# Masking the keys of three heads in one VectorE instruction, with q and k laid out by pair

### What is the reference?

```python
h = layernorm(x, norm1_g, norm1_b)                 # then cut into windows of N = 64 tokens
qkv = (hw @ qkv_w + qkv_b).reshape(Bw, N, 3, HEADS, HD)
q, k, v = ...                                      # (Bw, HEADS, N, HD)
attn = jnp.einsum('bhnd,bhmd->bhnm', q * SCALE, k)
attn = jax.nn.softmax(attn + bias[None], axis=-1)
out = jnp.einsum('bhnm,bhmd->bhnd', attn, v)       # heads joined, windows put back
x = shortcut + (out @ proj_w + proj_b)
h2 = layernorm(x, norm2_g, norm2_b)
mlp = jax.nn.gelu(h2 @ fc1_w + fc1_b, approximate=False) @ fc2_w + fc2_b
return x + mlp
```

### What was edited?

`mask_k` made three `tensor_scalar` instructions of 128x256, each with one head's column of `k_mask` as a per-partition scalar. It now makes one `tensor_tensor` of 128x768, whose second source is `k_mask` broadcast over units and tokens. To let one access pattern cover it, `qk_t` and `k_blocks` are laid out with the pair outside and b inside; ScalarE's copies out of PSUM and the operands of the scores matmuls follow that layout, with the same instructions and sizes.

```diff
-        qk_t = sb("qk_t", [128, 2, 2, 2, UNITS, TOK])
-        k_blocks = sb("k_blocks", [128, 2, 2, UNITS, HEADS, TOK])
+        qk_t = sb("qk_t", [128, 2, 2, 2, 2, 2 * TOK])
+        k_blocks = sb("k_blocks", [128, 2, 2, 2, 2, HEADS, TOK])
...
                             mm = pe.matmul(scores_ps[TOK * b:TOK * b + TOK, a, at:at + HEADS * TOK],
-                                           qk_t[rows, part, b, 0, u, :],
-                                           k_blocks[rows, part, b, u, :, :].rearrange("p h t -> p (h t)"),
+                                           qk_t[rows, part, 0, pair, b, TOK * e:TOK * e + TOK],
+                                           k_blocks[rows, part, pair, b, e, :, :].rearrange("p h t -> p (h t)"),
                                            start=True, stop=True)
...
-                act.activation(qk_t[:, part % 2, :, :, :, :].rearrange("p b m u t -> p b (m u t)"), pair_ps[:, :, :],
-                               ACT.Copy).then_inc(qk_ok, 1)
+                act.activation(qk_t[:, part % 2, :, :, :, :].rearrange("p m r b t -> p b (m r) t"),
+                               pair_ps[:, :, :].rearrange("p b (mr t) -> p b mr t", t=2 * TOK), ACT.Copy).then_inc(qk_ok, 1)
...
             def mask_k(p, ready, count):
                 part, pair = divmod(p % PAIRS, 2)
-                units = slice(2 * pair, 2 * pair + 2)
 
                 wait(dve, ready, count)
-                for h in range(HEADS):
-                    ins = dve.tensor_scalar(k_blocks[:, part, :, units, h, :], qk_t[:, part, :, 1, units, :],
-                                            k_mask[:, h:h + 1], None, ALU.mult)
-                ins.then_inc(k_ok, 1)
+                dve.tensor_tensor(k_blocks[:, part, pair, :, :, :, :].rearrange("p b e h t -> p (b e) h t"),
+                                  broadcast(qk_t[:, part, 1, pair, :, :].rearrange("p b (e t) -> p (b e) t", e=2),
+                                            2, HEADS),
+                                  broadcast(broadcast(k_mask, 1, 4), 3, TOK), ALU.mult).then_inc(k_ok, 1)
```

More of the change, by code:

```diff
@@ L534, in scores @@
                 for e in range(2):
-                    u = 2 * pair + e
                     at = HEADS * TOK * e
@@ L863, in _ @@
             act.wait_ge(first_qk_mm, 1)
-            act.activation(qk_t[:, 0, :, :, 0:2, :].rearrange("p b m u t -> p b m (u t)"),
+            act.activation(qk_t[:, 0, :, 0, :, :].rearrange("p m b t -> p b m t"),
                            qk_of(probs_t_ps)[:, :, :, 0:2 * TOK], ACT.Copy).then_inc(first_qk_ok, 1)
             act.wait_ge(qk_mm, 1)
-            act.activation(qk_t[:, 0, :, :, 2:UNITS, :].rearrange("p b m u t -> p b m (u t)"),
+            act.activation(qk_t[:, 0, :, 1, :, :].rearrange("p m b t -> p b m t"),
                            qk_of(pair_ps)[:, :, :, 2 * TOK:UNITS * TOK], ACT.Copy).then_inc(qk_ok, 1)
```

### Where does the old version spend its time?

How to read it: one execution, slowest core, us unless ns; L and a number is a source line. 1 busy time by engine, 2 the same in 40 slices (tenths; PEclk the granted TensorE clock), 3 DMA queues, 4 the chain that set the end, 5 groups by cost and what they waited for, 6 DMA issues and landing times.

```text
span 155.2 us, 4137 instructions; the slowest of 8 cores (147.6 to 155.2 us)
## 1 busy us (share of the span) xinstructions
PE 118.6 (76%) x1682; PEld 93.7 (60%) x1682; DVE 118.4 (76%) x301; ACT 80.9 (52%) x145; POOL 83.7 (54%) x128
## 2 busy tenths in 40 slices
PE   6565965972996974976694996589939979959992
PEld 3144644852685853765673685469737958848881
DVE  5884599999879999989998989996350399726541
ACT  3136274372088544467552386823297358838840
POOL 5347064357586259675369474379886222990000
PEclk9965598699699999999998799955685899999999
DMA  5899000000000000000000000000000001310113
GB/s 118 191 343 334 19 0 0 0 4 0 0 6 0 6 0 0 4 0 6 0 0 4 0 4 0 4 0 0 0 0 4 0 15 42 101 51 4 51 55 101
DMA packets 3346, 5.70 MB, mean 37 GB/s; under 512 B 256, under 2 KB 2688, under 8 KB 3200
## 3 DMA queue, kind: packets, MB, share of 16 engines
q1 hardware_dynamic: 3328, 5.45, 11.7%
HBM read 3.88 MB, written 1.57 MB: 35 GB/s over the span
## 4 chain that ended last, share of the span: by engine, by line
DVE 49%; PE 33%; issue 7%; ACT 4%; POOL 3%; DMA 2%; SPq 0%; DVEq 0%; POOLq 0%; ACTq 0%
DVE k_blocks L1032 21%; DVE biased L1041 8%; PE scores_ps L540 6%; DVE row_top L1046 6%; DVE stats L945 5%; PE probs_t_ps L617 4%; PE scores_ps L608 3%; PE probs_t_ps L554 3%; DVE tokens_both L1070 3%; PE pair_ps L516 2%; PE pair_ps L592 2%; DMA x_in<-x_front 2%; PE scores_ps L602 2%; PE mixed_ps L570 2%; PE single_ps L585 2%
## 5 line engine op out<-in xcount | busy, mean ns | idle before, releaser
L461 POOL TENSOR_TENSOR lowered<-biased,row_top 128x768 f32<-128x768 f32 x16 | 24.1, 1507 | 29.3 <-DVE row_top L1046 29.3
L1032 DVE TENSOR_SCALAR k_blocks<-qk_t,first_weights 128x256 f32<-128x256 f32 x48 | 36.8, 820 | 2.4 <-ACT qk_t L864 2.4
L540 PE MATMUL scores_ps<-k_blocks,qk_t 64*64 64x192 f32 x256 | 16.1, 373 | 22.1 <-DVE k_blocks L1032 22.1
L790 ACT ACTIVATE probs_t<-probs_t_ps 128x384 f32<-128x384 f32 x32 | 14.2, 489 | 27.0 <-PE probs_t_ps L554 26.6
L540 PEld LDWEIGHTS scores_ps<-k_blocks,qk_t 64*64 64x64 f32 x256 | 9.1, 145 | 24.8 <-DVE k_blocks L1032 24.1
L816 ACT ACTIVATE probs<-lowered 128x768 f32<-128x768 f32 x16 | 13.5, 845 | 13.3 <-POOL lowered L461 13.3
L395 POOL TENSOR_TENSOR rstd<-small,minus_half 128x8 f32<-128x8 f32 x12 | 20.0, 1675 | 0.0
L1070 DVE TENSOR_TENSOR tokens_both<-pair_ps,tokens_both 64x512 fp32r<-64x512 f32 x16 | 11.0, 689 | 10.2 <-ACT tokens_both L826 10.0
L1041 DVE TENSOR_TENSOR biased<-scores_ps,other_weights 128x768 f32<-128x768 f32 x16 | 15.3, 954 | 4.2 <-PE scores_ps L540 4.2
L1046 DVE TENSOR_REDUCE row_top<-biased 128x12 f32<-128x768 f32 x16 | 15.3, 954 | 0.6
L554 PE MATMUL probs_t_ps<-first_weights,probs 128*128 128x128 f32 x96 | 15.4, 302 | 0.0
(11 more groups left out here) (101 smaller groups left out, 216.4 us busy)
## 6 DMA issues: line engine op xcount, KB each, us to landing
x<-x_back SPq DMA_DIRECT2D x1, 1536.0 KB, 12.1
out<-x SPq DMA_DIRECT2D x8, 192.0 KB, 2.0
x_in<-x_front SPq DMA_DIRECT2D x3, 384.0 KB, 8.2
other_weights<-other SPq DMA_DIRECT2D x1, 472.0 KB, 7.4
x_in<-x_front SPq DMA_DIRECT2D x2, 192.0 KB, 2.9
first_weights<-first SPq DMA_DIRECT2D x1, 241.5 KB, 5.2
```

Source lines behind the costliest of these rows:

```text
L461: pool.tensor_tensor(lowered[:, p % 2, :, :], biased[:, p % 2, :, :], broadcast(row_top[:, p % 2, :], 2, TOK), ALU.subtract).then_inc(lowe ...
L540: mm = pe.matmul(scores_ps[TOK * b:TOK * b + TOK, a, at:at + HEADS * TOK], qk_t[rows, part, b, 0, u, :], k_blocks[rows, part, b, u, :, :]. ...
L790: act.activation(turned_probs_out(e), turned_probs(e), ACT.Copy).then_inc(probs_t_ok, 1)
L1032: ins = dve.tensor_scalar(k_blocks[:, part, :, units, h, :], qk_t[:, part, :, 1, units, :], k_mask[:, h:h + 1], None, ALU.mult)
```

### What were the times without the change?

| what | value |
|---|---|
| median of 3 runs | 157.14 us (155.09 to 157.79) |
| profiled execution | 156.99 us, span of its slowest core 155.2 us |
| spans of the eight cores | 147.6 to 155.2 us |
| busy: TensorE, VectorE, ScalarE, GpSimd | 118.6, 118.4, 80.9, 83.7 us |
| chain that ended last, VectorE and TensorE | 49% and 33% of the span |
| masking (L1032), 48 instructions | 36.8 us busy, 21% of the chain |
| granted TensorE clock of core 0 | 0.879 |

### What did the forecast say?

VectorE was taken to bound the kernel between about 13 and 104 us, its masking delaying TensorE. Saving 0.75 us in 15 pairs, about 11 us, with the 51 us MLP stretch unchanged, gave 146 us, range 142 to 151.

### Faster or slower?

New time over old: 0.866, so faster.

The changed kernel takes 135.05 us in the median of four runs (134.78 to 135.8), against 157.46 us for the kernel before: a ratio of 0.866, 95% interval 0.855 to 0.877. Executions of these kernels fall into a fast and a slow state, and a ratio here compares fast executions alone, so it can differ a little from the quotient of the two medians.

What follows compares the result with a forecast made beforehand.

Steps and rivals of the forecast that it cites:

- The cause: VectorE's masks: three instructions take 2.66 us waiting for GpSimd's memory port; one starting first saves 1.1 to 1.7 us each.
- The mask's new price: VectorE's mask as one two-source instruction of 768 columns: it gets the port before GpSimd's subtraction and ends after 0.97 us.
- The way to the other side: Masks in most pairs: wait for GpSimd's current instruction, then its 1.51 us subtraction; about 157 us, no separate chance given.
- The first step that failed: The 15 pairs: each falls from about 5.9 to about 5.1 us, 0.75 us less, about 11 us in all.
- The wait for late probabilities: TensorE in each pair: probabilities come 0.8 us later, so this wait takes over and part of the gain is lost.
- The second step that failed: The MLP stretch of 51 us behind the pairs: it has no masks and stays the same.

### Why was the forecast right in kind and half in size?

**The cause, as forecast.** The forecast said that the masks (the VectorE instructions that write k for the three heads of a pair) were long because they waited for a memory port held by GpSimd, and that one long instruction would get the port first and keep it. This is the main cause of the result. In the kernel before, GpSimd's subtraction is released by the same row maxima as the three masks; it starts 0.17 us after the first, and the second then lasts about 1.57 us instead of 0.34. In 6 of 15 masks the third was held as well, 0.91 us instead of 0.34, by a centring or a scaling that GpSimd ran right behind the subtraction; the forecast put the whole length down to the subtraction. With the three short instructions kept and GpSimd's subtraction held back until they were done, the kernel took 137.06 us, against 156.99 us without the hold and 135.05 us for the changed kernel. The wait is the cost, and who goes first decides it. The new layout alone was worth nothing (156.99 us, against 157.5 for the kernel before beside it), and the two-source form cut in three made it 162.53 us.

The Trainium skill, in "SBUF — State Buffer", section "SBUF: two separate sides", says that VectorE and GpSimd share one pair of ports under an exclusive lock which the first to start holds for its whole instruction, two SBUF inputs on VectorE included if GpSimd's instruction reads SBUF. The traces agree for the subtraction: the new mask takes 0.95 us where nothing stands before it, while the subtraction beside it grows from 1.51 to 2.12 us. They do not agree for GpSimd's inverse root, beside which the mask was not held (last section), and there the measurement decides.

**The mask's new price, as forecast.** 0.97 us was taken from another two-source addition of 768 columns; measured is a mean of 1.00 us over 16. The subtraction was to end about 0.8 us later; it takes 0.6 us longer where it is released by the maxima, and 0.48 us in the mean (1.51 to 1.98 us).

**The way to the other side** was that the mask would mostly find GpSimd in the middle of an instruction and then wait for the subtraction too. On the slowest core it did find GpSimd so in 7 of the 15 masks behind row maxima, but it never waited for the subtraction: two masks of 16 took 1.30 us and two about 1.02; the rest took 0.95 or 0.96. One of the longest:

```profile
50.69 1.30 DVE L1029 TENSOR_TENSOR k_blocks<-qk_t,first_weights 128x768 f32<-128x768 f32 x1
```

```profile
50.34 0.83 POOL L317 TENSOR_TENSOR centred<-x_in,small 128x384 f32<-128x384 f32 x1
51.13 2.19 POOL L461 TENSOR_TENSOR lowered<-biased,row_top 128x768 f32<-128x768 f32 x1
```

It waited for the rest of the centring (0.35 us over its usual 0.95), and when that ended, the mask went ahead of the subtraction behind it: the subtraction took 2.19 us.

**The first step that failed** is the new length of a pair, put at 5.1 us: 4.5 us of TensorE's work, and above it a wait for probabilities that come late. This was to bring 0.75 us in each of 15 pairs, 11 us. Measured between the first and the last row maxima, a pair went from 5.67 us (5.9 had been assumed) to 4.60 us on the slowest core: 1.07 us each, 16.1 us in all. On six of the eight cores it went to 4.45 us, 18.2 us in all. The two cores at 4.60 us had granted clocks of 0.86 between 16 and 41 us, the other six 0.94 to 0.98. Two windows of eight pairs show it (columns: from, to, length, busy of TensorE, its loads, VectorE, ScalarE, GpSimd, clock), before:

```profile
41.07:86.54 45.47, 34.80 (x596) 27.98 (x592) 42.78 (x92) 24.76 (x44) 28.66 (x36) 0.95 0.01 2
```

and after:

```profile
35.60:71.60 36.00, 34.01 (x600) 27.23 (x592) 32.34 (x76) 24.51 (x44) 31.80 (x36) 0.98 0.01 3
```

VectorE's work fell by 1.31 us a pair (10.44 / 8), and the pair itself by 1.18 us (9.47 / 8): nearly all of the saving stayed, where the forecast kept 0.75 us. TensorE's work was 4.35 us a pair before, not 4.5, and the estimate then laid 0.6 us of new waiting on top. The wait for late probabilities did appear, but with only 3.5 us over the whole kernel, since in the timeline TensorE has the next scores and a projection or a turning to do while the subtraction and the exponential run. In these eight pairs TensorE is busy for 94% of the time, VectorE for 90% and GpSimd for 88%. With a matmul of 1.07 us added to every pair the changed kernel took 144.40 us and a pair 4.98 us, 0.53 us more than on six cores without it, so TensorE was near its limit but not at it. Which wait sets the pair of 4.45 us was not settled.

**The second step that failed** is that the stretch behind the pairs, 51 us, has no masks and so stays. From the start of the last row maxima to the end, the slowest core went from 52.0 to 47.8 us. The instructions there are the same; the granted clock is not. On the slowest core of the kernel before, the granted TensorE clock fell to a mean of 0.61 over 16 us behind the last pair (most of it at 1.2 GHz, the lower of the two levels), and TensorE had paused ahead of nearly every scores matmul until then. The fastest core of the same execution ran that window at 0.99, and from its last row maxima to its end took 46.4 us, although it had paused as often. So the pauses alone don't say which core is hit. Two of eight cores were (52.0 and 52.1 us), and two of the kernel with the new layout alone (52.1 and 52.0 us); the other six cores before took 46.3 to 47.8 us, and on them the forecast of no change holds. After the change every core took 47.3 to 47.8 us, and a like window of the slowest (85 to 101 us) shows 0.89:

```profile
85.00:101.00 16.00, 12.48 (x155) 10.00 (x154) 8.29 (x28) 10.62 (x20) 15.34 (x23) 0.89 0.00 1
```

The control is the kernel before with one throwaway matmul in each pause: its masks were as slow as ever, its pairs took 85.3 us in place of 85.1, and yet it was 3.7 us faster than the kernel before (153.81 us), 3.4 us of it behind the pairs of the slowest core. It took away the two cores with 52 us, while the mean span of the eight stayed (150.6 and 150.4 us). The time is that of the slowest of eight cores, so this counts in full: fastest core against fastest core the change saves 16.9 us (147.6 to 130.7), in the mean of the eight 19.0 us (150.6 to 131.6), slowest against slowest 22.4. What decides which core gets the low clock stays open.

**What was left out of the sum** is the first 18 us. Between these two cores it shrank by 2.1 us: the very first mask, which waits for ScalarE and not for the row maxima, took 0.96 us in place of 1.91, and the first scores ran at a better clock. The cores of one kernel differ among themselves by as much (first maxima at 15.99 to 18.22 us before, 15.88 to 18.08 after; first mask 0.88 us on core 4 before, 1.38 us on core 0 after), and the mean of the eight moved by 0.8 us. How much of this term is due to the change stays open.

### What carries over to other kernels?

When several short VectorE instructions in a row have a fast and a very slow member, look at what GpSimd starts at the same moment. The cost here was a wait for its whole instruction, and it was removed by one instruction that starts first and leaves no gap, or by one semaphore that holds GpSimd back, as long as GpSimd's own result has slack. A forecast that takes back part of such a saving for a new wait should look for work that the waiting engine can do meanwhile; here the wait was laid on top of TensorE's work and hardly came. When a change closes pauses of TensorE, look also at what the slowest core loses to its lower clock in stretches that the change does not touch: compare it with the other cores of the same execution for its size. That part shows in the slowest core's time and hardly in the mean of the cores.

### What did the runs show of the hardware that was not expected?

GpSimd's inverse root did not hold the masks up. It lasts 1.66 us, and the mask that starts 0.79 us into it takes its usual 0.95 us, as it does in all three places where the two meet on the slowest core, while a mask that starts in the middle of a centring takes 1.30 us. From the timeline after:

```profile
54.07 1.66 POOL L395 TENSOR_TENSOR rstd<-small,minus_half 128x8 f32<-128x8 f32 x1
```

```profile
54.86 0.95 DVE L1029 TENSOR_TENSOR k_blocks<-qk_t,first_weights 128x768 f32<-128x768 f32 x1
```

The other is that GpSimd got in between two VectorE instructions that were ready back to back. In all three kernels with three short masks and no hold (the one before, the layout alone, and the two-source form in three) the second instruction is the one that waits (about 1.56 us, or 1.70 in the two-source form), with 0.16 to 0.17 us between the two starts in the pairs shown, less than the 0.34 or 0.41 us that the first one takes.
